# A two-layer graph kernel: the second layer's neighbour sums from 32-bit to 16-bit parts, with a DMA for the turn

### What does this kernel compute?

```python
h = relu(layernorm(x))
for l in range(5):                                   # first layer: five GRU steps
    agg = einsum('bij,bid->bjd', adj != 0, h @ weight[l])
    h = gru_cell(agg, h)
x = x + h * mask
h = relu(layernorm(x))
neighbor_sum = einsum('bnm,bmd->bnd', adj, h)        # second layer: the sums
agg = epsilon * h + neighbor_sum
h = silu(rmsnorm(agg @ W1 + b1) * rms_weight)        # 512 wide
x = x + h @ W2 + b2
```

### What does the change do?

Epsilon is now added to `adj` before it is turned, by GpSimd. ScalarE makes the sum's 16-bit high part, GpSimd the low part, and one DMA transpose turns both. The second norm's output is split in the same way (high part on ScalarE, low part on GpSimd), and the sums become three 16-bit products for each graph (high by high, high by low, low by high). The turn on TensorE and the addition on VectorE are gone, in the set-up too, where each was done for the first three tiles. All step numbers in both tables are new (39 steps a GRU step as before). The core of the diff:

```diff
-    back=3, sums=24, gram=29, mean_sq=32, rows=39, chunk0=35, chunk1=44, chunk2=49, chunk3=54,
-    project0=66, project1=74, project2=77, project3=82, turn_adj=63,
...
+    back=2, sums=26, gram=29, mean_sq=36, rows=39, chunk0=38, chunk1=44, chunk2=50, chunk3=62,
+    project0=65, project1=71, project2=76, project3=89,
...
+    add_eps=11, adj_hi=45, adj_lo=44, flip_adj=61, ln1_hi=18, ln1_lo=2,
 )
...
+            def begin(s, n, q):                      # SyncE
+                m = order(s, n)
+                if at(q, "flip_adj"):
+
+                    if m >= STREAMS:
+                        sp.wait_ge(sums_done, m - STREAMS + 1)
+                    sp.wait_ge(adj_lo, m + 1)
+                    sp.dma_start_transpose(adjT_parts[s][:, :, :, :].rearrange("p a g d -> p (a g) d"),
+                                           adj_parts[:, :, :].rearrange("p a c -> p (a c)")).then_inc(adjT_ready, 16)
...
+                if at(q, "ln1_lo"):                  # GpSimd
+                    pool.wait_ge(ln1_hi, m + 1)
+                    pool.tensor_tensor(ln1_parts[:, LO, :], ln_out[1][:, :, :].rearrange("p g d -> p (g d)"),
+                                       ln1_parts[:, HI, :], ALU.subtract).then_inc(ln1_lo, 1)
...
+                if at(q, "add_eps"):
+                    if isinstance(m, int) and m == 0:
+                        pool.wait_ge(eps_ready, 1)
+                    else:
+
+                        pool.wait_ge(adj_lo, m)
+                    pool.wait_ge(adj_loaded[s], 16 * n + 16)
+                    pool.tensor_tensor(adj_eps[:, :, :], adj_in[s][:, :, :],
+                                       eps_ident[:, :].unsqueeze(1).to_broadcast([P, GRAPHS, N]), ALU.add)\
+                        .then_inc(adj_added, 1)
+                if at(q, "adj_lo"):
+                    pool.wait_ge(adj_hi, m + 1)
+                    pool.tensor_tensor(adj_parts[:, LO, :], adj_eps[:, :, :].rearrange("p g d -> p (g d)"),
+                                       adj_parts[:, HI, :], ALU.subtract).then_inc(adj_lo, 1)
...
+                if at(q, "ln1_hi"):                  # ScalarE
+
+                    act.wait_ge(norm_ready[1], GRAPHS * m + GRAPHS)
+                    act.activation(ln1_parts[:, HI, :], ln_out[1][:, :, :].rearrange("p g d -> p (g d)"), ACT.Copy)\
+                        .then_inc(ln1_hi, 1)
...
+                if at(q, "adj_hi"):
+
+                    if not (isinstance(m, int) and m == 0):
+                        act.wait_ge(adjT_ready, 16 * m)
+                    act.wait_ge(adj_added, m + 1)
+                    act.activation(adj_parts[:, HI, :], adj_eps[:, :, :].rearrange("p g d -> p (g d)"), ACT.Copy)\
+                        .then_inc(adj_hi, 1)
...
-            def add_epsilon(s, m, bank):             # VectorE
-                dve.wait_ge(adj_turned, m + 1)
-                dve.tensor_tensor(adjT[s][:, :, :], bank[:, :].rearrange("p (g d) -> p g d", g=GRAPHS),
-                                  eps_ident[:, :].unsqueeze(1).to_broadcast([P, GRAPHS, N]), ALU.add)\
-                    .then_inc(adjT_ready, 1)
...
-            def turn_adj(s, n, bank):                # TensorE
-                pe.wait_ge(adj_loaded[s], 16 * n + 16)
-                for g in range(GRAPHS):
-                    ins = pe.transpose(bank[:, g * P:(g + 1) * P], adj_in[s][:, g, :], ident[:, :])
-                ins.then_inc(adj_turned, 1)
...
-                    pe.wait_ge(adjT_ready, m + 1)
-                    for g in range(GRAPHS):
-                        pe.wait_ge(norm_ready[1], GRAPHS * m + g + 1)
-                        ins = pe.matmul(b_q[:, g * P:(g + 1) * P], ln_out[1][:, g, :], adjT[s][:, g, :],
-                                        start=True, stop=True)
+                    pe.wait_ge(adjT_ready, 16 * m + 16)
+                    pe.wait_ge(ln1_hi, m + 1)
+                    for lp, ap in ((HI, HI), (HI, LO), (LO, HI)):
+                        if lp == LO:
+                            pe.wait_ge(ln1_lo, m + 1)
+                        for g in range(GRAPHS):
+                            ins = pe.matmul(b_q[:, g * P:(g + 1) * P], ln1_parts[:, lp, g * P:(g + 1) * P],
+                                            adjT_parts[s][:, ap, g, :], start=(lp == HI and ap == HI and g == 0),
+                                            stop=(lp == LO), skip_group_check=True)
```

More of the change, by code:

```diff
@@ L44 @@
 AT_LAYER = dict(
[L46 to L54, removed]
+    hidden_r_hi=3, hidden_r_lo=13, agg_of_hi=8, agg_of_lo=9, input_r=15, input_n=16, hidden_n=19, gate_z=25,
+    agg_hi=10, sigmoid_r=17, sigmoid_z=28, tanh=27, state_hi=33,
+    agg_lo=9, reset=18, add_input=19, z_state=27, mix=27, new_state=29, edges=12,
+    state_lo=17,
+    flip_hi=12, flip_lo=20,
 )
 AT_TAIL = dict(
-    back=3, sums=24, gram=29, mean_sq=32, rows=39, chunk0=35, chunk1=44, chunk2=49, chunk3=54,
-    project0=66, project1=74, project2=77, project3=82, turn_adj=63,
[L61 to L71, removed]
+    back=2, sums=26, gram=29, mean_sq=36, rows=39, chunk0=38, chunk1=44, chunk2=50, chunk3=62,
+    project0=65, project1=71, project2=76, project3=89,
+    spread1=10, spread0=29, relu1=18, sums_hi=29, copy_rows=42, sigmoid0=43, sigmoid1=48, sigmoid2=57, sigmoid3=68,
+    hi0=51, hi1=68, hi2=69, hi3=75, node_hi0=44,
+    x1=2, stats1=3, seen1=4, moments1=5, sums_lo=27, gram_prod=29,
+    mean_sq_read=34, norm0=41, norm1=42, norm2=47, norm3=59, out=85, stats0=11, seen0=17, moments0=21,
+    norm0_in=39, node_lo0=51,
+    silu0=25, silu1=31, silu2=36, silu3=53, x1_b2=6, pow1=0, pow_ms=24, pow0=14, lo0=35,
+    lo1=53, lo2=55, lo3=67, state0=62,
+    load_adj=7, load_res=36, load_x=20, store=89, flip_first=39,
+    add_eps=11, adj_hi=45, adj_lo=44, flip_adj=61, ln1_hi=18, ln1_lo=2,
 )
@@ L154, in gnn_pair_kernel @@
         edges = buf("edges", [GRAPHS, N], F16)
-        adjT = buf("adjT", [GRAPHS, N])
+        adjT_parts = buf("adjT_parts", [2, GRAPHS, N], F16)
         state = buf("state", [COLS])
@@ L179, in gnn_pair_kernel @@
         xin, x1 = ln_in
+        adj_eps = one("adj_eps", [GRAPHS, N])
+        adj_parts = one("adj_parts", [2, COLS], F16)
+        ln1_parts = one("ln1_parts", [2, COLS], F16)
         node0_parts = one("first_node_parts", [2, COLS], F16)
@@ L232, in gnn_pair_kernel @@
         state0_parts_ready, state0_ready = sem("state0_parts_ready"), sem("state0_ready")
-        adj_turned, adjT_ready = sem("adj_turned"), sem("adjT_ready")
+        eps_ready, adj_added = sem("eps_ready"), sem("adj_added")
+        adj_hi, adj_lo, adjT_ready = sem("adj_hi"), sem("adj_lo"), sem("adjT_ready")
+        ln1_hi, ln1_lo = sem("ln1_hi"), sem("ln1_lo")
         back_done, x1_ready, x1b2_ready = sem("back_done"), sem("x1_ready"), sem("x1b2_ready")
@@ L254, in exists, with schedule @@
             return not isinstance(n, int) or 0 <= STREAMS * n + s < COUNT
-        def schedule(eng, layer, tail, prepare, unrolled=False):
+        def schedule(eng, layer, tail, prepare, begin, unrolled=False):
             def phase(i, j):
@@ L272, in phase @@
                         prepare(*nxt, t)
+                    if exists(j, i):
+                        begin(j, i, t)
             def round_of(i):
@@ L378, in prepare @@
                     sp.wait_ge(edges_ready[s], n)
-                    sp.wait_ge(adj_turned, order(s, n - 1) + 1)
+                    sp.wait_ge(adj_added, order(s, n - 1) + 1)
                     load_adj(s, n)
@@ L387, in prepare @@
                     flip_first(m)
-            schedule(sp, layer, tail, prepare, unrolled=True)
+            def begin(s, n, q):
[6 more added lines that the diff above has]
+                                           adj_parts[:, :, :].rearrange("p a c -> p (a c)")).then_inc(adjT_ready, 16)
+            schedule(sp, layer, tail, prepare, begin, unrolled=True)
             for s in range(STREAMS):
@@ L456, in prepare, with begin @@
                     join_state0(order(s, n))
+            def begin(s, n, q):
+                m = order(s, n)
+                if at(q, "add_eps"):
[11 more added lines that the diff above has]
+                                       adj_parts[:, HI, :], ALU.subtract).then_inc(adj_lo, 1)
             rstd(0, 0)
             join_state0(0)
-            schedule(pool, layer, tail, prepare)
+            schedule(pool, layer, tail, prepare, begin)
         @block.scalar
@@ L555, in prepare, with begin @@
                     node_hi0(m)
+            def begin(s, n, q):
+                m = order(s, n)
+                if at(q, "adj_hi"):
[4 more added lines that the diff above has]
+                        .then_inc(adj_hi, 1)
             setup()
-            schedule(act, layer, tail, prepare)
+            schedule(act, layer, tail, prepare, begin)
         @block.vector
@@ L605, in setup @@
                                          in1=rms_w[:, :], op0=ALU.mult, op1=ALU.mult).then_inc(xout_ready, 1)
[L606 to L609, removed]
```

(17 more changed lines are left out.)

### What does the profiler show before the change?

How to read it: one execution, slowest core, us unless ns; L and a number is a source line. 1 busy time by engine, 2 the same in 40 slices (tenths; PEclk the granted TensorE clock), 3 DMA queues, 4 the chain that set the end, 5 groups by cost and what they waited for, 6 DMA issues and landing times.

```text
span 1102.0 us, 21498 instructions
## 1 busy us (share of the span) xinstructions
PE 1036.3 (94%) x7250; PEld 591.1 (54%) x7250; DVE 967.8 (88%) x2106; ACT 770.6 (70%) x1416; POOL 668.7 (61%) x616
## 2 busy tenths in 40 slices
PE   5678999999999999999999999999999999999875
PEld 4234555555555555555555555555555555555443
DVE  5378999999999999999999999999999999998642
ACT  2256777777777777778777777787777777877642
POOL 1123656666666666667676666676666666766554
PEclk8699999999999999999999999999999999999976
DMA  5123344233323332333233323332333233432110
GB/s 126 39 51 67 75 77 87 56 74 74 86 67 81 81 82 57 79 68 86 67 81 81 80 58 75 73 86 67 81 81 78 60 72 75 82 63 54 43 29 20
DMA packets 245238, 77.66 MB, mean 70 GB/s; under 512 B 177232, under 2 KB 244944, under 8 KB 245200
## 3 DMA queue, kind: packets, MB, share of 16 engines
q1 hardware_dynamic: 245200, 77.19, 31.2%
HBM read 26.81 MB, written 8.39 MB: 32 GB/s over the span
## 4 chain that ended last, share of the span: by engine, by line
PE 51%; issue 13%; DVE 13%; POOL 12%; ACT 5%; DMA 3%; SPq 1%; POOLq 0%; DVEq 0%
PE b_g L836 28%; PE b_a L836 5%; PE b_p L965 4%; PE b_q L836 4%; POOL state_parts L423 3%; PE b_a L847 3%; POOL active L445 3%; POOL active_parts L449 2%; DVE ln_out L650 2%; PE b_q L923 2%; DVE b_a L695 2%; POOL rms L439 2%; DVE reset_hn L681 1%; DVE nmix L701 1%; DMA node_parts<-state_parts 1%
## 5 line engine op out<-in xcount | busy, mean ns | idle before, releaser
L836 PE MATMUL b_g<-state_parts,w_state 128*128 128x512 f16 x1152 | 324.7, 381 | 11.2 <-DVE reset_hn L681 7.1
L836 PE MATMUL b_g<-agg_parts,w_agg 128*128 128x512 f16 x960 | 242.7, 382 | 9.4 <-ACT agg_parts L502 7.7
L423 POOL TENSOR_TENSOR state_parts<-state,state_parts 128x512 f16<-128x512 f32 x160 | 185.7, 1160 | 69.1 <-ACT state_parts L521 67.9
L445 POOL TENSOR_TENSOR active<-normed,sigm 128x512 f32<-128x512 f32 x128 | 163.1, 1274 | 90.7 <-ACT sigm L544 90.7
L836 PEld LDWEIGHTS b_g<-state_parts,w_state 128*128 128x128 f16 x1152 | 102.7, 100 | 102.9 <-DVE reset_hn L681 21.7
L521 ACT ACTIVATE state_parts<-state 128x512 f16<-128x512 f32 x160 | 100.7, 629 | 80.8 <-DVE state L707 79.9
L836 PEld LDWEIGHTS b_g<-agg_parts,w_agg 128*128 128x128 f16 x960 | 92.4, 98 | 120.8 <-DVE agg_parts L675 10.9
L449 POOL TENSOR_TENSOR active_parts<-active,active_parts 128x512 f16<-128x512 f32 x128 | 147.3, 1162 | 0.5 <-ACT active_parts L548 0.5
L681 DVE SCALAR_TENSOR_TENSOR reset_hn<-b_g,hn_bias,rgate 128x512 f32<-128x512 f32 x160 | 119.6, 748 | 22.1 <-PE b_g L836 19.7
L514 ACT ACTIVATE ncand<-npre,bih_in 128x512 f32<-128x512 f32 x160 | 115.0, 719 | 26.4 <-DVE npre L688 26.4
L836 PE MATMUL b_a<-agg_parts,w_agg 128*128 128x512 f16 x480 | 131.7, 384 | 0.0
(11 more groups left out here) (115 smaller groups left out, 1735.4 us busy)
## 6 DMA issues: line engine op xcount, KB each, us to landing
xin<-in_x_dram SPq DMA_DIRECT2D x32, 256.0 KB, 3.2
adj_in<-in_adj_dram SPq DMA_DIRECT2D x32, 256.0 KB, 3.2
xres<-in_x_dram SPq DMA_DIRECT2D x32, 256.0 KB, 3.5
out_dram<-xout SPq DMA_DIRECT2D x32, 256.0 KB, 2.5
node_parts<-state_parts SPq DMA_TRANSPOSE x256, 2.4
w_in<-in_L_gnn_W_dram SPq DMA_DIRECT2D x2, 256.0 KB, 4.5
first_state_parts<-first_node_parts SPq DMA_TRANSPOSE x32, 3.8
gru_in<-in_L_gnn_weight_dram SPq DMA_DIRECT2D x1, 320.0 KB, 3.3
```

The lines of the kernel that those rows point to most:

```text
L423: pool.tensor_tensor(state_parts[s][:, LO, :], state[s][:, :], state_parts[s][:, HI, :], ALU.subtract).then_inc(h_lo[s], 1)
L445: pool.tensor_tensor(active[c][:, :], normed[c][:, :], sigm[c][:, :], ALU.mult)\
L836: ins = pe.matmul(out[:, :], w[:, wp, g * P:(g + 1) * P], parts[:, ap, :], start=(first and k == 0), stop=(last and k == len(which) - 1))
```

### How long did it take before?

| what | value |
| --- | --- |
| median of 3 runs | 1107.39 us (1106.1 to 1107.76) |
| profiled execution: its time, its span | 1104.17 us, 1102.0 us |
| TensorE (PE) busy | 1036.3 us, 94% of the span |
| VectorE (DVE) busy | 967.8 us, 88% |
| ScalarE (ACT) busy | 770.6 us, 70% |
| GpSimd (POOL) busy | 668.7 us, 61% |
| share of the chain that ended last | PE 51%, issue 13%, DVE 13%, POOL 12%, ACT 5%, DMA 3% |

### What did the forecast say?

TensorE, busy 594.03 of 600 us, was taken to bound the kernel between the ramps; 0.72 us a tile less over about 28 full tiles was counted as 20 us, so 1107.4 - 20 = 1087 us, range 1076 to 1103.

### What happened to the run time?

Run time went down by 1.2%.

| | before | after |
| --- | --- | --- |
| median | 1106.74 us (4 runs, 1104.45 to 1107.76) | 1093.05 us (4 runs, 1091.31 to 1094.51) |
| ratio | 1 | 0.9878, 95% interval 0.9856 to 0.9901 |
| span of the profiled execution | 1102.0 us | 1092.7 us |
| mean period of 18 tiles (six rounds of the three streams), from the start of the 7th tile's sums to that of the 25th's | 31.53 us | 31.02 us |

The change made the kernel faster by 1.2%, 13.7 us by the medians. The period fell by 0.51 us a tile; with the 25 or so tiles that pass at an even pace that is 13 us.

What follows compares the result with a forecast made beforehand.

Steps and rivals of the forecast that it cites:

- Whatever leaves TensorE's program should leave the time: Between the ramps: TensorE, busy 594.03 of 600 us, sets the pace, so 0.72 us a tile less work shortens the kernel.
- 0.44 + 0.95 - 0.67 = 0.72 us a tile: TensorE per tile: four 32-bit transposes (0.44) and 32-bit sums (0.95) go, twelve 16-bit products (0.67) come.
- some 2 us more at the last tile and less in the set-up: Ramps: the norm's split adds a copy and a subtraction at the last tile; set-up loses three turns and three additions.
- VectorE stays about a microsecond under TensorE: VectorE per tile: 29.8 us now, less one addition, against a new period of 30.75 us.
- 24.4 us a tile and no bound: GpSimd per tile: 20.8 us plus 3.6 us for one addition and two subtractions, 79% of a 30.75 us period.
- The other side that was feared: GpSimd's 1.16 us subtraction delays the rms TensorE awaits: 0.44 us lost in 28 tiles, 1120 us; chance of slower 0.11.

### Why was the prediction right in its direction and too high in its size?

**The main cause.** The kernel is faster because the turn of adj left TensorE, in an order in which that time could be used. With the turn's four 32-bit transposes put back on TensorE at one place in the changed kernel (its 16-bit sums and its order kept), the period rose from 31.02 to 31.60 us and the kernel took 1105.52 us, ratio 1.0005 to the kernel before. The other half is the order: with the turn and VectorE's addition left out of the kernel before and its order kept, the kernel took 1104.83 us, ratio 1.0001, and the new arithmetic in the old order, with its new operations at steps chosen by hand, took 1146.03 us. The new order with the turn's work in it and the removed turn in the old order were each worth nothing; together they bring 13.7 us.

**"Whatever leaves TensorE's program should leave the time" is the step that failed.** It was concluded from a TensorE that was busy for 594 of 600 us with hardly a wait. In the old order 0.44 us less on TensorE left the period at 31.53 us: idle time of the same length, in the same place, took the turn's slot, because the next gate product goes into a bank that VectorE's instruction `reset_hn` has to read first. In the new order, leaving out four of the twelve products of the sums (0.22 us) changed the period from 31.02 to 31.01 us, and the time came back as a wait for the low part of the sums, which VectorE makes. A chain over ScalarE and VectorE was as long as TensorE's work in both orders; an engine without waits need not be the only bound. The Trainium skill, in "Trainium Kernel Development and Optimization", section Performance Expectations, calls matmul busy time "a bad metric for how close a kernel is to roofline". These traces agree: in the kernel without the turn TensorE had 8.4 us less to do in 600 us (0.44 us in each of 19 tiles), took as long, and was still busy for 588.88 us, against 594.03 with the turn.

The direction came out right all the same, and in part by luck: the sum nowhere counts the new order, without which the removed turn was worth nothing.

**The size.** 1087 us was forecast and 1093.05 measured, inside the range of 1076 to 1103. The prediction took 0.44 + 0.95 - 0.67 = 0.72 us a tile off TensorE and counted 28 tiles, 20 us. The terms of the work were right (the new sums take 0.67 us and the turn is gone), but the period fell by 0.51 us, and 25 tiles at that pace give 13 us, against 13.7 measured. The missing 0.21 us came back as waits. These are the starts around TensorE's clearest gaps in a tile, first of the kernel before, then of the changed one (start, us, what; at the full pace three products with 512 columns take 0.65 us from start to start, twelve with 128 columns 0.67, four 0.22):

```profile
525.28 0.39 PE L847 MATMUL b_a<-edges,node_parts 128*128 128x128 f16 x4
525.69 0.82 PE L836 MATMUL b_q<-sum_parts,w 128*128 128x512 f16 x3
526.79 0.65 PE L946 MATMUL b_p<-ident,rms 128*128 128x128 f32 x4 [0.27 <-POOL rms L439]
```

```profile
502.15 0.81 PE L874 MATMUL b_q<-sum_parts,w 128*128 128x512 f16 x3
503.21 0.82 PE L874 MATMUL b_g<-state_parts,w_state 128*128 128x512 f16 x3 [0.25 <-DVE reset_hn L727]
...
509.34 0.83 PE L1003 MATMUL b_p<-w,active_parts 128*128 128x128 f16 x12
510.26 0.82 PE L874 MATMUL b_g<-state_parts,w_state 128*128 128x512 f16 x3
...
525.51 0.81 PE L874 MATMUL b_a<-agg_parts,w_agg 128*128 128x512 f16 x3
526.35 0.82 PE L874 MATMUL b_q<-sum_parts,w 128*128 128x512 f16 x3
```

The two before add up to 0.19 + 0.45 = 0.64 us, the three after to 0.41 + 0.25 + 0.19 = 0.85 us, and all three of these wait for VectorE. So the new order traded the old waits for somewhat longer ones, and 0.72 - 0.21 = 0.51 us of the work was left as gain. What the change did to the ramps, some 2 us more at the last tile and less in the set-up by the forecast, is not shown: the first sums start between 105.86 and 110.97 us in the six traces with the new arithmetic, against 108.02 and 108.65 us in the two with the old.

**"VectorE stays about a microsecond under TensorE", so no bound.** The sum was nearly right: 572.07 / 600 x 31.02 = 29.6 us a tile, against the 29.1 that follow from the prediction (29.8 less one addition of 0.68). The conclusion was wrong, for total busy time says nothing of where in the order an engine is late. Beside the turn VectorE's relief was worth nothing: with the addition of epsilon put back on it as well as the turn on TensorE, the period was 31.60 us, as with the turn alone.

**GpSimd.** 24.4 us a tile and no bound was forecast; 475.76 / 600 x 31.02 = 24.6 us was measured, and it was no bound in the new order, where TensorE has no wait for GpSimd from 300 to 900 us. In the old order, with the new operations at steps chosen by hand, its place in the order held the kernel, though it was busy for only 443.40 of 600 us: TensorE waited 11.8 us of 600 for the norm's low part from GpSimd.

**The other side that was feared**, a subtraction ahead of the rms on GpSimd in every tile, did not come: TensorE's wait for the rms, 5.2 us of 600 before, is gone from the changed kernel's waits. Nor did it come with the new arithmetic in the old order: there the wait for the rms was 4.9 us, as before, and the kernel lost its time elsewhere, with 17.0 us of waits for the norm's two parts.

**What stays open.** How the gain splits between the 16-bit sums and the turn in the new order was not measured with the old sums in place; the turn alone, put back at one place, costs all of it, and another place might have cost less. Which of VectorE's three waits a better order could remove wasn't tried either. One of them contains a collision between VectorE and GpSimd: without it the period was 30.92 us, but that run adds a wait of its own, so 0.09 us a tile is the least that the collision costs.

### What carries over to other kernels?

When an engine is full and a second chain has the same length, removing work from the engine only uncovers the chain: look at what the next instruction in the slot waits for, and when that is ready, before counting the slot as a gain. Where every engine runs a fixed order, work and order have to be changed together; the removed turn alone and the new order with the turn in it were both worth nothing here. A cheap test is to put the removed work back, or to leave a little more out, and to see whether the period follows.

### What did the runs show of the hardware?

**VectorE and GpSimd block each other.** A VectorE subtraction with two operands in SBUF took 681 ns in the kernel before, where GpSimd was idle beside it, and 960 ns in the changed kernel, where GpSimd's subtraction beside it went from 1162 to 1610 ns. With one of the operands in PSUM they took 679 and 1150 ns. In the changed kernel VectorE began 0.37 us before GpSimd's earlier product ended and lost 0.28 us, and GpSimd's next instruction, which began 0.59 us before VectorE's ended, then lost 0.45 us; that looks like two instructions that wait for each other's end in turn, rather than sharing, though no run tests it. The Trainium skill, "SBUF — State Buffer", section SBUF: two separate sides, says that a VectorE instruction with two SBUF inputs and a GpSimd instruction that reads SBUF hold a shared pair of ports by an exclusive lock, and that the loser blocks fully. The durations agree in kind, but the losses are shorter than the overlaps. One operand in SBUF can be enough: with the turn left out of the kernel before, VectorE's `edges` (adj to 16 bits, one operand) began 0.60 us before the end of a GpSimd subtraction and took 878 ns, against 417 ns in the kernel before, where GpSimd was idle beside it; the subtraction kept its 1.16 us.

**After an idle time of about 1 us TensorE's clock fell twice, but not each time.** In the changed kernel's trace, one transpose of a low half landed 4.05 us after its issue instead of the usual 2.4. TensorE idled for 1.08 us, worked on at the full clock until about 179.6 us and then ran at half of it (1.2 GHz); from 179.5 to 183.0 us the mean granted clock is 0.52 (timeline):

```profile
177.84 0.40 PE L885 MATMUL b_a<-edges,node_parts 128*128 128x128 f16 x4 [1.08 <-DMA node_parts<-state_parts]
...
179.58 1.44 PE L874 MATMUL b_g<-agg_parts,w_agg 128*128 128x512 f16 x3
180.82 1.49 PE L874 MATMUL b_q<-sum_parts,w 128*128 128x512 f16 x3
```

From 179.58 to 180.82 three products took 1.24 us, where the three before them took 0.64 us, and that tile took 33.92 us instead of 31.0. The same came again near the end of the trace: a transpose landed after 4.15 us, TensorE idled for 1.18 us until 987.00, and the granted clock was 0.50 from 988.8 to 992.0 us. But an idle time of 1.79 us before 104.32 us in the same trace and one of 1.35 us before 179.08 us in the run with the turn put back were followed by no fall, so the traces don't show what decides it. Both falls lie outside the stretch from 300 to 900 us, where the granted clock is 1.00, so they touch the ramps and not the period.
